# A KAN feed-forward on three elementwise engines: GpSimd's clamp with add in place of subtract, and the steps of VectorE and ScalarE in another order

## The diff under test

GpSimd's clamp `min(dist, 2h) - 2h` becomes `min(dist, 2h) + (-2h)`, with the same value, from column 7 of `kn`. In a function pair ScalarE does the absolute value ahead of the first square, and VectorE does both products of the second function between the product and the result of the first. The waits and the counts of the semaphores stay as they are, but for one more wait for `s_neg`.

```diff
@@ GpSimd, job
-                    nc.gpsimd.tensor_scalar(neg[:, h], dist, kn[:, 1:2], kn[:, 1:2], ALU.min, ALU.subtract).then_inc(s_neg, 1)
+                    nc.gpsimd.tensor_scalar(neg[:, h], dist, kn[:, 1:2], kn[:, 7:8], ALU.min, ALU.add).then_inc(s_neg, 1)
@@ ScalarE, function_pair
                 else:
                     act.wait_ge(s_bas, HALF * at + 1)
-                nc.scalar.activation(ps[:, P_BANK, :], neg[:, h, j, :], ACT.Square, bias=kn[:, 1:2], scale=2.0)\
-                    .then_inc(s_psq, 1)
-
                 knot = HALF * h + 2 * j + 3
                 act.wait_ge(s_near, GB * at + j + 1)
                 nc.scalar.activation(ps[:, S_BANK[j], :], near[:, h, j, :], ACT.Abs, bias=neg_knots[:, knot:knot + 1])\
                     .then_inc(s_peak, 1)
+                act.wait_ge(s_neg, at + 1)
+                nc.scalar.activation(ps[:, P_BANK, :], neg[:, h, j, :], ACT.Square, bias=kn[:, 1:2], scale=2.0)\
+                    .then_inc(s_psq, 1)
                 act.wait_ge(s_peak, GB * at + j + 1)
@@ VectorE, job
                         nc.vector.scalar_tensor_tensor(ps[:, P_BANK, :], neg[:, h, j, :], kn[:, 0:1], ps[:, P_BANK, :],
                                                        ALU.add, ALU.mult).then_inc(s_inner, 1)
+                        a = ps[:, S_BANK[j], :]
+                        dve.wait_ge(s_ssq, 2 * (GB * at + j + 1))
+                        nc.vector.scalar_tensor_tensor(outer[:, h, j, :], a, kn[:, 1:2], outer[:, h, j, :],
+                                                       ALU.subtract, ALU.mult).then_inc(s_prod, 1)
+                        nc.vector.scalar_tensor_tensor(a, a, kn[:, 0:1], inner[:, h, j, :], ALU.subtract, ALU.mult)\
+                            .then_inc(s_prod, 1)
+
                         if j == 0:
                             dve.wait_ge(s_cube, at + 1)
                         dve.wait_ge(s_inner, GB * at + j + 1)
                         o = slot(n, HALF * h + 2 * j + 1)
                         nc.vector.scalar_tensor_tensor(o, ps[:, P_BANK, :], 0.0, cube[:, h, j, :], ALU.min, ALU.subtract)\
                             .then_inc(s_bas, 1)
-
-                        a = ps[:, S_BANK[j], :]
-                        dve.wait_ge(s_ssq, 2 * (GB * at + j + 1))
-                        nc.vector.scalar_tensor_tensor(outer[:, h, j, :], a, kn[:, 1:2], outer[:, h, j, :],
-                                                       ALU.subtract, ALU.mult).then_inc(s_prod, 1)
-                        nc.vector.scalar_tensor_tensor(a, a, kn[:, 0:1], inner[:, h, j, :], ALU.subtract, ALU.mult)\
-                            .then_inc(s_prod, 1)
                         dve.wait_ge(s_prod, 2 * (GB * at + j + 1))
```

## What the kernel has to compute

```python
def b_splines(x, grid, k):
    x = x[..., None]
    bases = ((x >= grid[:-1]) & (x < grid[1:])).astype(x.dtype)
    for j in range(1, k + 1):
        left = (x - grid[:-(j + 1)]) / (grid[j:-1] - grid[:-(j + 1)])
        right = (grid[j + 1:] - x) / (grid[j + 1:] - grid[1:-j])
        bases = left * bases[..., :-1] + right * bases[..., 1:]
    return bases

def kan_layer(x, grid, w_base, w_spline):
    base = jax.nn.silu(x) @ w_base.T
    bases = b_splines(x, grid, K)
    spline = jnp.einsum('nig,oig->no', bases, w_spline)
    return base + spline
...
h = kan_layer(xf, grid, w1_base, w1_spline)
out = kan_layer(h, grid, w2_base, w2_spline)
```

## Where the time went without the edit

| | |
|---|---|
| time before, median of 3 runs | 544.89 us (544.25 to 545.64) |
| the profiled execution: its own time | 546.12 us |
| its span in the profile | 544.3 us |
| TensorE (PE) busy | 423.8 us, 78% |
| VectorE (DVE) busy | 393.0 us, 72% |
| ScalarE (ACT) busy | 380.7 us, 70% |
| GpSimd (POOL) busy | 338.3 us, 62% |
| chain that ended last | ACT 35%, POOL 28%, PE 25%, DVE 6% |
| largest line of that chain | POOL L421, 26% |

### One profiled run, no edit

One profiled execution on the slowest core, in us unless ns is written; L12 is line 12 of the kernel. 1 busy time (PEld: TensorE's weight loads), 2 busy tenths in 40 slices (PEclk: granted clock), 3 DMA queues, 4 the chain that ended last, 5 costly groups with the idle time before them and its releaser, 6 DMA issues.

```text
span 544.3 us, 4349 instructions
## 1 busy us (share of the span) xinstructions
PE 423.8 (78%) x1036; PEld 193.1 (35%) x1036; DVE 393.0 (72%) x649; ACT 380.7 (70%) x634; POOL 338.3 (62%) x206
## 2 busy tenths in 40 slices
PE   3999975989957863408999999995797299767665
PEld 3334552645714321103444444441342144221211
DVE  4999968533366667877556777787687876787876
ACT  2572365263658877878747878787878788888782
POOL 9000021133288688787937888988688887888880
PEclk9999988897885995857999999997799599778887
DMA  8300000000000000000000000000000000000000
GB/s 328 165 2 0 0 0 2 0 0 1 0 1 2 0 0 1 0 0 1 1 0 1 0 0 0 21 1 1 0 0 1 19 0 1 0 0 0 20 0 20
DMA packets 3206, 7.98 MB, mean 15 GB/s; under 512 B 368, under 2 KB 2672, under 8 KB 2928
## 3 DMA queue, kind: packets, MB, share of 16 engines
q1 hardware_dynamic: 2608, 7.08, 3.3%
q10 hardware_dynamic: 576, 0.66, 0.5%
HBM read 6.69 MB, written 1.05 MB: 14 GB/s over the span
## 4 chain that ended last, share of the span: by engine, by line
ACT 35%; POOL 28%; PE 25%; DVE 6%; issue 4%; DMA 1%; SPq 0%; ACTq 0%; DVEq 0%; POOLq 0%
POOL arena L421 26%; ACT arena L619 8%; ACT arena L624 7%; PE ps L1004 6%; PE ps L807 4%; ACT ps L642 4%; ACT arena L646 4%; ACT ps L637 4%; ACT arena L645 3%; PE ps L789 3%; PE ps L918 2%; ACT arena L656 2%; PE ps L818 1%; DMA x<-in_x 1%; ACT arena L701 1%
## 5 line engine op out<-in xcount | busy, mean ns | idle before, releaser
L421 POOL TENSOR_SCALAR arena<-arena,kn 128x1024 f32<-128x1024 f32 x40 | 151.0, 3776 | 71.5 <-ACT arena L619 71.5
L1047 PE MATMUL ps<-arena,w 128*128 128x512 f32 (+1 forms) x288 | 148.0, 662 | 41.3 <-DVE arena L1347 16.7
L1004 PE MATMUL ps<-arena,w 128*128 (+1 forms) x216 | 97.7, 615 | 30.1 <-ACT arena L708 23.2
L1047 PEld LDWEIGHTS ps<-arena,w 128*128 128x128 f32 x288 | 56.3, 207 | 131.9 <-issue 81.8
L427 POOL TENSOR_TENSOR arena<-arena 128x1024 f32<-128x1024 f32 x40 | 94.2, 2354 | 0.0
L1330 DVE SCALAR_TENSOR_TENSOR ps<-arena,kn,ps 128x512 f32<-128x512 f32 x80 | 60.3, 754 | 44.3 <-ACT ps L637 43.7
L624 ACT ACTIVATE arena<-arena 128x1024 f32<-128x1024 f32 x40 | 42.3, 1057 | 59.4 <-POOL arena L421 59.4
L1336 DVE SCALAR_TENSOR_TENSOR arena<-ps,arena 128x512 f32 (+1 forms) x80 | 55.3, 692 | 28.4 <-DVE ps L1330 12.1
L1004 PEld LDWEIGHTS ps<-arena,w 128*128 128x128 f32 x216 | 42.6, 198 | 85.8 <-issue 61.8
L1341 DVE SCALAR_TENSOR_TENSOR arena<-ps,kn,arena 128x512 f32<-128x512 f32 x80 | 60.0, 749 | 15.7 <-ACT arena L646 14.7
L1347 DVE SCALAR_TENSOR_TENSOR arena<-ps,arena 128x512 f32 (+1 forms) x80 | 55.4, 692 | 8.3 <-DVE ps L1343 0.5
(11 more groups left out here) (177 smaller groups left out, 446.9 us busy)
## 6 DMA issues: line engine op xcount, KB each, us to landing
w<-in_w SPq DMA_DIRECT2D x2, 2304.0 KB, 13.5
x<-in_x SPq DMA_DIRECT2D x4, 256.0 KB, 5.1
out<-t SPq DMA_DIRECT2D x4, 256.0 KB, 2.2
arena<-in_wa ACTq DMA_DIRECT2D x1, 288.0 KB, 4.4
arena<-in_wb SPq DMA_DIRECT2D x1, 256.0 KB, 6.0
consts<-in_consts ACTq DMA_DIRECT2D x1, 192.0 KB, 3.4
arena<-in_consts ACTq DMA_DIRECT2D x1, 136.0 KB, 5.6
vecs<-in_vecs ACTq DMA_DIRECT2D x1, 28.0 KB, 4.6
```

The source lines that it names most:

```text
L421: nc.gpsimd.tensor_scalar(neg[:, h], dist, kn[:, 1:2], kn[:, 1:2], ALU.min, ALU.subtract).then_inc(s_neg, 1)
L1004: ins = nc.tensor.matmul(ps[:, m, :], w1[:, k, m * P:(m + 1) * P], operand(n, k), start=(k == 0), stop=(k == SLOTS - 1))
L1047: ins = nc.tensor.matmul(out_bank(c), w2[:, m, k, :], operand(n0 + m, k), start=(m == 0 and k == 0), stop=(m == MT - 1 and k == SLOTS - 1))
```

## On the chip

Slower: a run takes 0.94% more time than it did.

| | before | after |
|---|---|---|
| median time, four executions each | 545.26 us (544.25 to 546.08) | 550.2 us (549.71 to 551.21) |
| ratio, 95% interval | | 1.0094 (1.0069 to 1.0119) |
| profiled span | 544.3 us | 548.9 us |
| VectorE busy | 393.0 us | 380.4 us |
| ScalarE busy | 380.7 us | 379.6 us |

What follows compares the result with a forecast made beforehand. Circles of waits between engines were taken to bound the kernel: +6 to +11 us from the longer circle through VectorE's first result, ring waits added, some clamp gain at chunk starts, about +6.5 us in sum: 551.5 us, range 545.5 to 560.

Steps and rivals of the forecast that it cites:

- A second circle closes: ScalarE's wait ahead of a pair for VectorE's first result: 4.70 us a pair, some 0.1 less without the dependent-step gap.
- About 12 jobs lose 0.5 to 0.9 us each: Jobs from about 290 us on: 18.4 to 18.8 us each against 17.87, +6 to +11 us in all.
- VectorE's waits for a free slot of the ring of operands: VectorE's waits for a free ring slot, absorbed so far, were to pass to ScalarE; no separate size given.
- If the subtract is what costs: GpSimd's clamp at L421, 3.79 us: an add could take 2.3 us off each, and ScalarE would no longer wait.
- The strongest way to the other side: Pair to pair takes 4.3 us, not 4.6, the clamp falls to 1.5 us, the kernel ends near 535 us; faster 0.15.
- From about 290 us on no engine is full: From about 290 us on, jobs run one after another, paced by a circle of waits, 17.87 us a job.

## Looking back

### Why the kernel became slower, and which steps of the prediction held

**The main cause: VectorE's new order put the result that frees the shared PSUM bank behind both products.** ScalarE opens each function pair with a wait for the first result of the pair before. That result used to come right after VectorE's first step of the pair; now it comes two VectorE steps later, and those steps wait for ScalarE's last square of the pair. So the waits close a circle in which ScalarE's four steps and VectorE's three come one after another: a pair costs 4.56 us, a job of four pairs 18.23 us, where the circle through GpSimd's clamp had set 17.87. Four runs show it. VectorE's new order alone took 556.19 us against 545.01 before, 4.67 us a pair. ScalarE's new order alone took 542.63 us. The full change with this one wait moved behind the absolute value, a step that does not touch the shared bank, took 542.93 us against 550.2. And the kernel before with a clamp of minimum and maximum, 1.19 us long in place of 3.78 (and giving other values), took 491.87 us in its one execution: the clamp had set the pace there.

Point by point:

- *A second circle closes and costs 4.6 to 4.7 us a pair, whatever the clamp costs.* The mechanism was right, and a pair took 4.56 us, just under the lower figure. The difference to the upper figure is ScalarE's part, 1.81 us in place of 1.91, since no step of it follows the one that it reads, and 0.72 in place of 0.75 us for the result and the release after it. With the clamp at 1.19 us in place of 3.78 the changed kernel kept its 4.56 us.
- *About 12 jobs lose 0.5 to 0.9 us each, +6 to +11 us.* The term was too large. Ten jobs lost 0.36 us each, two that cross from one chunk to the next gained 0.18 us each, and the twelve together lost 3.3 us. The gap between two nearly equal circles is a small difference of large sums: 0.1 us in a pair's 4.6 is worth 0.4 us in a job, as much as the whole loss of one.
- *What the sum left out: the tail.* Behind the last clamp there is no other ScalarE work to hide the circle behind, and the last stretch grew from 22.06 to 23.96 us, 1.9 us of the 4.6 in the span. The jobs ahead of the twelve gave 0.6 us back. The predicted 551.5 us stands near the measured 550.2 partly by luck: this missing term made up for the oversized one.
- *VectorE's waits for a free slot of the ring of operands now pass to ScalarE.* Not seen. Ahead of its first result VectorE waited 14.3 us for TensorE before and 5.3 us after. What is left lies between 266 and 281 us, where three pairs come 6.89 and 8.65 us apart in both kernels; behind 285 us there were seven such waits before, 3.1 us together, and there are none after.
- *If the subtract is what costs, an add could take 2.3 us off each clamp.* It does not: the clamp took 3776 ns with the subtract and 3775 ns with the add, and the kernel with the add alone measured 1.0005 (0.9989 to 1.002) of before. The other clamps of this kernel, on which the estimate rested, take minimum and maximum; with a maximum in second place this step, too, fell to 1.19 us. So the cheap kind of step was there, but an add is not of it, and the clamp gave nothing back at the starts of chunks.
- *The strongest way to the other side (clamp at 1.5 us and pairs at 4.3 us, 535 us)* failed in both conditions: the clamp stayed at 3.78 us and the pairs came at 4.56.
- *From about 290 us on no engine is full.* A wrong reading: TensorE is busy all of the 80 us from 290 to 370 us in the trace before. It did no harm to the sum, as the jobs begin 17.87 us apart in that stretch and behind it alike.

The two reorderings pull against each other. ScalarE's alone is worth 2.4 us (542.63 against 545.01): in each pair a step no longer follows at once the one whose result it reads, which had cost 0.1 us, and the jobs begin 17.66 us apart, not 17.87. VectorE's alone costs 11 us, though it, too, parts such steps and VectorE is busy 380.2 us in place of 393.0. Together they gave +4.9 us.

The chain of the page can mislead here. After the change it has TensorE at 42% in place of 25%, with an unbroken stretch from 246.8 to 356 us. Yet jobs there begin 18.2 us apart (clamps at 303.10 and 357.78 us, three jobs later). With the old orders and the clamp of 1.19 us three jobs of the same stage took 14.8 to 15.8 us each, so TensorE was not what held them.

### What to carry to other kernels

Before a step is moved to fill a gap behind a dependent one, look at who waits for the step that is pushed back: here the early result that freed a shared buffer was worth more than the filled gaps of 0.2 us. Write down each circle of waits (steps, hand-overs and the buffer that closes it) and compare their lengths; a change to one matters only as far as it is the longest, and shortening another one then gives little: 2.6 us off every clamp gave 53 us under the old orders and 6.7 us under the new. Where a wait stands for one buffer, put it directly ahead of the step that writes that buffer, and give the other buffers waits of their own.

### What the runs showed of the hardware

GpSimd's step of two operations on a 128 x 1024 tile took 3.78 us for minimum and subtract as for minimum and add, and 1.19 us for minimum and maximum, on operands of the same place and shape. Why an arithmetic second operation costs 2.6 us more was not tried. The minimum and maximum on 128 x 512 took 763 ns (L424), so 512 columns more cost (1189 - 763) / 512 = 0.83 ns each. The Trainium skill, "GPSIMD Engine Reference", section "3.1 Elementwise — side-by-side cycle accounting", gives 769 ns measured for 512 elements of a tight loop, at about 1.8 cycles an element; this trace agrees at 512 columns with its 763 ns. At 1,024 those 1.8 cycles would make an estimated 1.54 us, where 1.19 us was measured, and the measurement counts. The same section puts a body of one or two operations at 1.03 cycles an element, which at its 1.2 GHz makes an estimate of 0.86 ns, near the 0.83 ns between the two shapes here. The 3.78 us of minimum and add lies far above all of these.

The old orders with that cheaper clamp took 491.87 us (one execution), 53 us less than before, and the new orders 543.48 us: what the shorter step was worth differed by a factor of eight with the length of the other circle (52.7 against 6.7 us).
